# Transposed loads of x on SyncE's queue instead of ScalarE's, and two PSUM banks instead of four in the first FFN product

### Which function is being tuned?

```python
xn = _layernorm(x, axis=-1)
x = x + _L0_attn_ref(xn, ...) + _L0_ffn_ref(xn, ...)

# attention: window of 16 keys, 8 heads of 128, ALiBi bias, RMS norm on q and k
scores = jnp.einsum('bhqd,bhkd->bhqk', q, k) * scale + bias[None]
probs = jax.nn.softmax(scores, axis=-1)
y = jnp.einsum('bhqk,bhkd->bhqd', probs, v)
return y.transpose(0, 2, 1, 3).reshape(Bx, Tx, N_HEADS * HEAD_DIM) @ wo

# FFN: F = 4096, H = 1024, E = 8
h = jax.nn.relu(jnp.einsum('bsh,oh->bso', x, gate_w1) + gate_b1)
g = (jnp.einsum('bso,eo->bse', h, gate_w2) + gate_b2).mean(axis=1)
mW1 = W1 + jnp.einsum('be,efh->bfh', g, TW1)
mW2 = W2 + jnp.einsum('be,ehf->bhf', g, TW2)
mb1 = b1 + g @ Tb1; mb2 = b2 + g @ Tb2
u = jax.nn.gelu(jnp.einsum('bsh,bfh->bsf', x, mW1) + mb1[:, None, :])
out = jnp.einsum('bsf,bhf->bsh', u, mW2) + mb2[:, None, :]
```

### What does the change do?

The eight transposed loads of `xt`, with the waits that stand before them, are issued from SyncE's queue in the gate stage and in attention. In the first FFN product the tiles rotate over two PSUM banks (`pA`, `pB`) in place of four, with the wait for the GELU two tiles back in place of four.

```diff
@@ emit_ln_gate
             if gb >= 1:
-                cx.wait_at("scalar", "t", bk["xt_gate_t"][-1])
-            cx.wait("scalar", "d_xw0", "d_xw1")
+                cx.wait_at("sync", "t", bk["xt_gate_t"][-1])
+            cx.wait("sync", "d_xw0", "d_xw1")
             for hc in range(8):
-                cx.dma("scalar", s["xt"][:, hc * HS:(hc + 1) * HS],
+                cx.dma("sync", s["xt"][:, hc * HS:(hc + 1) * HS],
                        ap["xnd"][gb * SC: gb * SC + HS, hc * 128:(hc + 1) * 128],
                        "d_xt", transpose=True)
@@ emit_attn
         for ci in range(NCH):
             sc0 = ci * SC
-            cx.wait_at("scalar", "t", bk["xt_war"])
-            cx.wait("scalar", "d_xw0", "d_xw1")
+            cx.wait_at("sync", "t", bk["xt_war"])
+            cx.wait("sync", "d_xw0", "d_xw1")
             for hc in range(8):
-                cx.dma("scalar", s["xt"][:, hc * HS:(hc + 1) * HS],
+                cx.dma("sync", s["xt"][:, hc * HS:(hc + 1) * HS],
                        ap["xnd"][sc0: sc0 + HS, hc * 128:(hc + 1) * 128],
                        "d_xt", transpose=True)
@@ emit_ffn
                     ft = fb * 4 + fl
-                    pX = (pA, pB, pC, pD)[ft % 4]
-                    if len(bk["gelu_a"]) >= 4:
-                        cx.wait_at("tensor", "a", bk["gelu_a"][-4])
+                    pX = pA if ft % 2 == 0 else pB
+                    if len(bk["gelu_a"]) >= 2:
+                        cx.wait_at("tensor", "a", bk["gelu_a"][-2])
```

### Where does the old version spend its time?

The page is one execution under the profiler, slowest core; times in us unless marked ns, Lnnn a source line. Parts: engine busy times, 40 slices in busy tenths (PEclk is TensorE's granted clock), DMA queues, the critical chain, the costliest instruction groups (busy, mean ns, idle before and its releaser), DMA issues.

```text
span 3461.1 us, 17415 instructions; the slowest of 8 cores (3407.9 to 3461.1 us)
## 1 busy us (share of the span) xinstructions
PE 1183.5 (34%) x4955; PEld 486.6 (14%) x5044; DVE 972.4 (28%) x943; ACT 365.8 (11%) x755; POOL 5.5 (0%) x11
## 2 busy tenths in 40 slices
PE   0242432562353236224431250020202016757474
PEld 0111111220121112111210020000000002222121
DVE  1111110035325532551445214434343420000000
ACT  1111120320120012002100010000000002011010
POOL 0000000000000000000000000000000000000000
PEclk9776666875686578558655585555656568979898
DMA  9213213016505541652246547787879764464544
GB/s 186 75 50 92 56 59 60 0 37 199 172 1 189 198 134 37 218 175 93 92 169 215 168 119 231 235 195 221 200 237 200 225 189 111 94 132 96 128 96 107
DMA packets 466034, 475.33 MB, mean 137 GB/s; under 512 B 362579, under 2 KB 362963, under 8 KB 465812
## 3 DMA queue, kind: packets, MB, share of 16 engines
q1 hardware_dynamic: 345060, 248.90, 26.3%
q10 hardware_dynamic: 116400, 214.81, 21.5%
q0 software_dynamic: 4480, 10.50, 2.0%
HBM read 357.91 MB, written 42.01 MB: 116 GB/s over the span
## 4 chain that ended last, share of the span: by engine, by line
DMA 35%; PE 24%; DVE 17%; SPq 7%; issue 6%; ACT 6%; ACTq 4%; DVEq 1%
DMA O_s<-TW 23%; DVE accv_s L90 8%; SPq L95 7%; PE pC L74 5%; DMA O_s<-m2d 5%; PE pA L74 5%; PE pD L74 4%; ACTq L95 4%; PE pB L74 4%; PE pU L74 4%; DVE rz_s L90 3%; PE pE L74 2%; DMA O_s<-xad 2%; DVE mwov_s L90 2%; DMA xnd<-xnb_s 2%
## 5 line engine op out<-in xcount | busy, mean ns | idle before, releaser
L90 DVE SCALAR_TENSOR_TENSOR accv_s<-O_s,gbc_s,accv_s 128x1024 f32<-128x1024 f32 x448 | 575.1, 1284 | 720.0 <-DMA O_s<-TW 696.1
L74 PE MATMUL pA<-O_s 128*128 128x512 bf16 x373 | 134.4, 465 | 847.4 <-DMA O_s<-m2d 590.2
L74 PE MATMUL pU<-rz_s,e0f_s 128*128 128x512 f32 x64 | 59.1, 1079 | 388.4 <-DVE rz_s L90 388.4
L74 PEld LDWEIGHTS pA<-O_s 128*128 128x128 bf16 x384 | 40.5, 110 | 954.1 <-issue 940.1
L74 PE MATMUL pC<-O_s,xt_s 128*128 128x512 bf16 x256 | 85.0, 492 | 241.9 <-DMA xt_s<-xnd 237.5
L90 DVE TENSOR_TENSOR O_s<-pA,O_s 128x512 f32<-128x512 f32 x4 | 2.8, 691 | 550.7 <-PE pU L74 550.7
L85 ACT ACTIVATE O_s<-pA,mb_s 128x512 bf16<-128x512 f32 x32 | 22.0, 687 | 1198.6 <-PE pA L74 1198.6
L90 DVE TENSOR_SCALAR_CACHE_REDUCE junk_s<-O_s 128x1024 f32<-128x1024 f32 x32 | 38.8, 1213 | 317.2 <-ACT hrelu_s L85 316.5
L74 PE MATMUL pD<-O_s 128*128 128x512 bf16 (+1 forms) x444 | 126.7, 365 | 0.5
L90 DVE RECIPROCAL rz_s<-pE 1x512 f32<-1x512 f32 x32 | 104.8, 3311 | 74.4 <-PE pE L74 74.4
L74 PE MATMUL pC<-O_s 128*128 128x512 bf16 (+1 forms) x437 | 124.6, 365 | 0.3
(11 more groups left out here) (137 smaller groups left out, 1378.2 us busy)
## 6 DMA issues: line engine op xcount, KB each, us to landing
O_s<-TW SPq DMA_DIRECT2D x256, 512.0 KB, 5.7
O_s<-TW ACTq DMA_DIRECT2D x256, 512.0 KB, 7.4
O_s<-x SPq DMA_DIRECT2D x16, 1024.0 KB, 5.7
accv_s<-W SPq DMA_DIRECT2D x32, 512.0 KB, 3.9
accv_s<-W ACTq DMA_DIRECT2D x32, 512.0 KB, 6.5
xnd<-xnb_s ACTq DMA_DIRECT2D x32, 256.0 KB, 3.1
O_s<-x ACTq DMA_DIRECT2D x16, 512.0 KB, 3.6
xad<-O_s ACTq DMA_DIRECT2D x16, 512.0 KB, 2.9
```

The costliest lines, as they stand in the source:

```text
L74: i = self.eng.matmul(out, lhsT, rhs, start=start, stop=stop, skip_group_check=skip)
L90: i = getattr(self.eng, name)(*args, **kw) if self.on(who) else None
```

### How fast was the old version?

| | |
|---|---|
| time, median of 2 runs | 3499.69 us (3475.52 and 3523.87) |
| the profiled execution | 3462.64 us |
| its span, slowest core (4) | 3461.1 us; the other cores 3407.9 to 3449.7 us |
| mean granted TensorE clock, core 4 | 0.700 of full speed |
| busy: TensorE / VectorE / ScalarE | 1183.5 / 972.4 / 365.8 us |
| chain that ended last, largest shares | DMA TW loads 23%, VectorE on `accv` 8%, SyncE's queue 7%, ScalarE's queue 4% |
| TensorE idle before `pC`, waiting for `xt` | 343.9 us, 8 times |
| one GELU, 128x512, mean | 687 ns |

### What did the forecast say?

The prediction took VectorE, building weight groups before the K halo copy, to bound the attention seams. From 3499.69 us, three seams added a net 15 us and the other parts about zero, giving 3515 us, range 3472 to 3552.

### What happened to the run time?

Run time went down by 0.55%.

The changed kernel takes 3453.27 us (median of 27 runs) and the kernel before, in 26 runs, 3475.15 us. The ratio is 0.9945, with a 95% interval from 0.9921 to 0.9968: faster by about 19 us. Of the two runs of before that the forecast started from (median 3499.69 us), 3475.52 is near the median of the 26 and 3523.87 far above it.

The account below looks back on a forecast made before the run.

Parts of the forecast that it names:

- the chain (landed writes, eight issues, landing, TensorE): Gate stage: the transposed loads' path to TensorE stays the same on SyncE's queue; no change in time forecast.
- the moved band loads: Gate stage: x bands load behind the transposes, from about 228 on; VectorE needs one only after that block: no cost.
- The first attention chunk: First attention chunk: SyncE's queue waits for the bias row first, but the transposes escape its small writes: about zero.
- The seams between chunks: Three attention seams: TensorE starts 9.7 us later, 4.9 us return per seam; net 15 to 29 us, likeliest 15.
- the worst case: Attention seams: 9.7 us added at each of three and nothing returned, 29 us.
- The two banks: First FFN product: GELU uses 0.69 of a tile's 1.73 us, about 1 us to spare less the handovers, no stall.
- The rival: First FFN product: bank handover exposes about 1 us per 128 GELU tiles, about 3640 us; over 2% slower, chance 0.08.

### Why was the prediction wrong?

The forecast was 3515 us, 15 us slower than the 3499.69 us then at hand. Measured were 3453.27 us and a ratio of 0.9945: 19 us faster. Times of parts are means over the eight cores where nothing else is said.

**The main cause of the gain: the change moves the loads of the next x bands behind the transposed loads in the gate stage.** SyncE's queue is in order, so once the transposes stand in it, two loads of 1 MB of x for the next block wait for them. Before, the second of them went out together with the last row store of the block, for which the transposes wait. That wait fell from 3.8 to 2.1 us a block, 10.2 of the 13.5 us that blocks 1 to 6 of the eight became shorter. With every transpose left on ScalarE's queue and only the x bands held back behind the transposed loads, those blocks took 353.2 us in place of 368.5 and the kernel ran at 0.9929 of its time before (0.9887 to 0.9972); with the gate part of the change alone 353.0 us and 0.9925 (0.9883 to 0.9967). So the queue of the transposes is not what counts. Nor may the bands start beside the transposes: held back only until the store had landed, they left the store's wait at 2.1 us but stretched the issue of the transposes from 10.4 to 13.5 us, and the blocks took 372.4 us.

**The step that failed: "In the gate stage the chain (landed writes, eight issues, landing, TensorE) stays the same on another queue."** The links stay the same, their lengths don't. The prediction put the moved band loads at no cost and no gain: it asked only whether they would come late for VectorE (they don't), and not what they collide with when they come early. The stage gave 17.3 us where nothing was forecast. It could be read from the timeline of before, where a band load starts beside the store and 3.92 us pass from store to transpose: in the gate's last block, with no band left to load, the same wait is 2.09 us on average. The Trainium skill, page DMA: Bandwidth & Descriptors, section "Issuing engines are not separate DMA queues", says that DMAs started from several engines save only the time to start them; its section "Queues, rings and completion order" says that each DMA engine goes round the queues packet by packet. The trace agrees with the first: a load on SyncE's queue stretched a store on ScalarE's from 2.1 to 3.8 us. Packets taking turns would fit this too, but no run here shows them.

**A second gain in the same stage: TensorE's clock.** A block's four tiles take 20.3 us when the clock falls to 1.2 GHz for one product behind the first tile (3.49 us at a granted clock of 0.56, on one core), and 18.7 us when it doesn't (1.89 us at 1.00). The shorter time stood in 3 of 48 blocks before and in 23 of 48 after, which is 3.6 us over six blocks; it stood in 30 with only the bands held back and in 28 with the gate part alone. The clock had risen to 2.4 GHz in the second product of the first tile before it fell. Why it falls less often is open. A shorter block isn't the condition: with the bands held back only until the store had landed, the blocks were longer than before (372.4 us for six, against 368.5), and 22 of 48 still had the shorter time.

**The first attention chunk was put at zero and gave 6.5 us.** The mechanism was named (the transposes escape eight small stores of the mixed bias) and not sized. From the gate's result to the first halo projection it took 40.2 us and takes 33.7. With those stores alone moved, to the other queue, and the transposes started ahead of them, it took 34.0 us, no less: they cost by running at the same time, not by their place in a queue. The Trainium skill, page DMA: Bandwidth & Descriptors, section "Rules for kernel authors", says that transfers under 64 KB pay mostly overhead and are to be merged. The trace agrees: eight stores of 0.5 KB took 14.4 us on core 4 with no other transfer beside them (12.2 us on average).

**The seams between chunks were right in kind, and cost less than the lower end of their forecast.** There the transposed loads now come behind the last weight group, and TensorE waits for them. Forecast, a seam: 9.7 us more for the transposes behind the last weight group and 4.9 us back from weight groups without their traffic, 4.8 net, and nothing back in the worst case. Measured from the copy to the first evicted product: 17.2 us in place of 7.3, 9.9 more; and 3.9, 7.2 and 6.2 us back, so 12.6 us net over three seams, where "15 to 29 us" were forecast: what comes back was sized a little low. With attention's part alone it was again 12.6 us, and the kernel's ratio 1.0038 (0.9990 to 1.0086).

**The two banks were right, as far as the traces show.** A GELU of 0.69 us leaves 1.04 of a tile's 1.73 us, the handover fits in, and the tiles that share a set of weights still follow at 1.73 us. The rival, a stall of about 1 us in each of 128 tiles, did not come about: from the first of a chunk's 32 GELUs to the last it takes 80.1, 81.0 and 79.8 us in the last three chunks, 79.1, 80.7 and 79.2 before. The banks were not changed alone.

**The start value was high.** 3499.69 us was the median of two runs 48 us apart; 26 runs gave 3475.15. That is 25 of the 62 us between forecast and median.

**The balance**, mean of the cores: gate stage -17.3, first chunk -6.5, seams +12.6, rest of attention -2.5, FFN -3.6 us, -17.3 together, beside the timed -19. The FFN's part isn't a finding: its length from the first GELU to the end was 1470.6 to 1506.7 us in traces with the same FFN code.

### What carries over to other kernels?

Moving a DMA to another queue also moves everything that stands behind it there: list those transfers, and ask not only whether they come in time but what they no longer collide with. A prefetch with slack should start after the short store and the loads on the critical chain, by a wait or by its place in the queue, and not as soon as its buffer is free. A block that lacks the prefetch, such as the last of a loop, shows in the old trace what the chain costs without it.

### What I had not expected of the hardware

- A store of 256 KB that lands in 2.1 us alone takes 3.8 us when a 1 MB load starts with it on another queue, and 2.4 us on average (2.1 to 3.1) when such a load follows it by 0.5 us on its own queue. These are times from its issue to the first transpose, which waits for it.
- Two 1 MB loads that start together with eight transposes stretch their issue from 10.4 to 13.5 us on average (11.9 to 17.2); one that starts 1.7 us ahead doesn't (10.2 us on average).
- Eight stores of 128 elements of 4 bytes and eight transposed loads slow each other whether or not they share a queue: 12.2 us for the stores alone, 20.8 us with the transposes behind them and 27.0 us with the transposes ahead on the other queue (means of the cores).
- TensorE's clock fell to its lower level once behind a block's first tile in 45 of 48 blocks before, and in 18 to 26 of 48 in the five traces with the store's wait at 2.1 to 2.4 us, one of them with blocks longer than before. The cause is open.
